# A decoder's first cross attention: another order of the work inside a step, and value products in pairs

## The chip, the cores and the metric

The kernel runs on all eight cores of one Trainium2 chip. Each core gets its own rotation of the eight sequences (slot 0 is its own), computes alone, and writes one sequence's result; there is no exchange between cores. The metric is the device time in microseconds (us) of the slowest core. TensorE is called PE here, VectorE DVE, ScalarE ACT, GpSimd POOL, SyncE SP.

## What is computed

A decoder of four layers on `x` (8 sequences of 56 tokens, width 128), with a context of 1500 rows of 128 for each sequence. Each layer is self attention or a scan, cross attention to the context, and a feed-forward part. The change is in layer 0's cross attention, and in a small way in those of layers 2 and 3. Layer 0's is, for each sequence (written out from the reference's projections, rotary positions and softmax):

```
q = rope(layernorm(x) @ Wq.T)            # 56 x 128, 8 heads of 16
k, v = split(ctx @ Wkv.T);  k = rope(k)  # 1500 x 128 each
out = softmax(q k.T / 4) v               # per head, over 1500 keys
x = x + out @ Wout.T
```

Layer 1's cross attention uses the Gram matrices of the contexts (context transposed times context), which are made along the way ("G" below).

## The kernel before

**Steps.** Each core does layer 0 for all eight sequences ("slots"). Cross attention runs in steps b = -1 (the head) to 8. Four sequences are in work at once: step b scores and sums slot b, finds the maxima of slot b + 1, turns the context of slot b + 3 into keys, and that of slot b + 1 into values. A step has 13 places (m = 0 to 12; "plan slots"). At each of the first twelve places PE does one *score unit* (four matmuls: 125 keys by 4 x 112 scores, `score_unit(m)`), ACT takes its exponential, and PE does a *pv unit* (`pv_unit`, eight f32 matmuls with 17 columns of values, in the trace 16 records) for an earlier place, LAG = 2 places behind.

**The other work of a place** is written out by hand in two strings, `X0_HEAD` for b = -1 and `X0_PLAN` for the other steps, places parted by `|`. The letters:

- T0 to T2: a third of the transposed context, high half by ACT (line 685), low half by POOL (line 711); waits for its load
- K0 to K2, R0 to R2: key products and turned key products of one third, three matmuls of 500 columns each; DVE multiplies each by its rotary table (line 704), POOL adds them (line 714)
- H0 to H2: high half of the keys by ACT (693), low half by POOL (717)
- V0 to V2: a third of the values, twelve matmuls; ACT copies them (689)
- G0 to G3, N0: the four parts of a Gram matrix, PE, in steps -1, 2 and 5, and its copy by ACT (696)
- DG0, SH0: the negated maxima on a diagonal (DVE 1043), one matmul that makes the shift row of them, and its copy into row 96 of the queries by ACT (960)
- F0: the gather matmuls and, on DVE, the division of the step before's output (1033)
- Q0, Q1: rotation and halves of the queries of slots 2 to 7, head only

`X0_MAXIMA` and `HEAD_MAXIMA` say how many of a step's twelve *maximum units* stand at each place: one matmul of 500 columns, and a maximum over them by DVE (line 1021). Two PSUM banks serve them, so PE can be two ahead of DVE. `ACT_LATE` and `DVE_LATE` put the letters named in them so many places later on that engine than on PE. Each engine walks the same places in order (`lead0`), and an engine that waits at one place does nothing of the next.

**SyncE** walks the steps too (`x0_sp`). Its issues wait in order: in step b the load of the transposed context of slot b + 4 (`load_ctxt`, after the T of slot b + 3), then the key halves of slot b + 3 out to memory (`keep_keys`, after H2 on POOL), six query loads, the key stack back in (`stack_keys`), and in some steps a context load or a wide load of weights:

```
if has_b:
    if 0 <= b < B - 4:
        load_ctxt(sp, b + 4)
    keep_keys(sp, b + 3)
    ...
    stack_queries(b + 3)
    stack_keys(sp, b + 3)
```

**Ahead of the head** PE does norm, query projections, two parts of the Gram matrix of slot 2, the 16 matmuls that stack the first queries (`QUERY_ROWS`), and the other two parts. `keep_clock(n, times)` issues so many matmuls of 256 columns that nobody reads.

**The later cross attentions** (`xo_pe`, layers 2 and 3) work on the core's own sequence in 24 places with the same pair of a score unit and a pv unit two places behind.

## Time and profile before

| | |
|---|---|
| median of 3 runs | 646.33 us (645.55 to 653.45) |
| the profiled execution | 650.99 us |
| its slowest core, first to last instruction | 649.2 us (core 3; the others 632.6 to 648.3) |
| PE, DVE, ACT, POOL busy on core 3 | 572.1, 355.6, 333.3, 162.9 us |
| mean granted clock of PE | 0.877 on core 3, 0.895 on core 2, 0.908 to 0.934 on the others |

The profile is one execution, and its numbers are those of core 3 where no other is named. A matmul's record runs to the end of its result, so that records overlap; the distance between two starts tells what a unit costs PE. The granted clock is a share of 2.4 GHz; 0.50 is the 1.2 GHz level. Idle time is put down to what released the engine.

### The profile page before, as it was taken

The page shows a single profiled execution, that of the slowest core. Times are in us where ns is not written, and L with a number is a line of the kernel's source. Part 1 is how long each engine was busy: PE and PEld are TensorE (multiplying, and loading weights), DVE is VectorE, ACT ScalarE, POOL GpSimd, SP SyncE. Part 2 cuts the span into 40 slices and gives each one's busy share as a digit, 9 for nine tenths or more (in the row PEclk, how much of TensorE's full clock was granted, in tenths as well). Part 3 has the DMA queues.
Part 4 walks back from the last instruction along what each step waited for, and adds up shares of the span by engine and source line. Part 5 has one row for each costly group of instructions (what it writes and reads, how often), then busy time and mean ns, then how long its engine had stood idle before and what let it go on. Part 6 is the DMA issues. An engine that isn't in the chain of part 4 may idle for free.

```text
span 649.2 us, 14130 instructions; the slowest of 8 cores (632.6 to 649.2 us)
## 1 busy us (share of the span) xinstructions
PE 572.1 (88%) x5983; PEld 375.2 (58%) x5983; DVE 355.6 (55%) x688; ACT 333.3 (51%) x630; POOL 162.9 (25%) x136
## 2 busy tenths in 40 slices
PE   3888988779999999999979788997878898899897
PEld 2344756435676567678447554444557577566565
DVE  1587442286746775622467923565466465663573
ACT  2222454133565455564965623996436556277363
POOL 1683330252554357800200001000035530000000
PEclk8777697566888888999998967999899998999999
DMA  8700176217467653751000001000921443400000
GB/s 240 238 29 2 48 128 168 49 76 167 132 213 233 171 125 102 203 173 40 22 2 2 2 1 33 1 2 0 295 109 48 51 50 48 51 3 1 2 2 3
DMA packets 14244, 52.97 MB, mean 82 GB/s; under 512 B 4444, under 2 KB 4700, under 8 KB 12902
## 3 DMA queue, kind: packets, MB, share of 16 engines
q1 hardware_dynamic: 14182, 52.07, 30.6%
q8 instruction: 47, 0.77, 0.5%
q14 instruction: 15, 0.12, 0.1%
HBM read 44.18 MB, written 7.89 MB: 80 GB/s over the span
## 4 chain that ended last, share of the span: by engine, by line
PE 56%; DVE 25%; ACT 9%; issue 4%; DMA 4%; POOL 1%; SPq 0%; DVEq 0%; ACTq 0%; POOLq 0%
PE PS L256 54%; DVE MX L1021 4%; DVE MX L2156 2%; DMA R<-ctx 2%; DMA W<-small 2%; DVE KS L704 1%; ACT R L1372 1%; ACT R L1380 1%; ACT RS L320 1%; PE PS L1332 1%; DVE PX L534 1%; DVE WB L1122 1%; ACT KS L1178 1%; DVE Z L555 1%; DVE PX L549 1%
## 5 line engine op out<-in xcount | busy, mean ns | idle before, releaser
L1021 DVE TENSOR_REDUCE MX<-PS 128x1 f32<-128x500 f32 x96 | 60.7, 673 | 31.4 <-PE PS L256 30.8
L256 PE MATMUL PS<-IDH 128*128 128x256 f16 x504 | 68.1, 278 | 0.0
L256 PEld LDWEIGHTS PS<-QS,KS 97*125 97x125 f16 (+1 forms) x480 | 47.4, 150 | 15.8 <-issue 3.5
L256 PEld LDWEIGHTS PS<-IDH 128*128 128x128 f16 x504 | 49.3, 102 | 11.1 <-issue 3.0
L256 PE MATMUL PS<-QS,KS 97*125 97x112 f16 (+1 forms) x480 | 51.7, 234 | 0.7 <-ACT QS L960 0.7
L714 POOL TENSOR_TENSOR KS<-KS 128x500 f32<-128x500 f32 x24 | 29.8, 1241 | 86.8 <-DVE KS L704 86.8
L256 PE MATMUL PS<-KS,QS 96*128 96x500 f16 (+1 forms) x120 | 47.2, 431 | 4.1 <-DVE QS L2151 1.6
L256 PE MATMUL PS<-QS,WB 128*128 128x448 f16 (+1 forms) x240 | 46.9, 315 | 0.0
L256 PE MATMUL PS<-KS 56*64 56x56 f32 (+3 forms) x616 | 33.6, 251 | 9.5 <-DVE KS L1695 2.3
L256 PEld LDWEIGHTS PS<-KS 64*64 64x64 f32 (+3 forms) x616 | 31.1, 162 | 16.8 <-ACT KS L1403 5.2
L704 DVE TENSOR_TENSOR KS<-PS,KS 128x500 f32<-128x500 f32 x48 | 31.3, 672 | 16.2 <-PE PS L256 15.9
L1861 POOL TENSOR_SCALAR WB<-WB 128x512 f32<-128x512 f32 x8 | 12.6, 1580 | 101.0 <-ACT DG L1849 82.0
L256 PE MATMUL PS<-R,WSO 128*128 128x500 f16 x126 | 36.8, 427 | 0.2 <-DVE R L1561 0.2
L256 PEld LDWEIGHTS PS<-QS,WB 128*128 128x128 f16 (+1 forms) x240 | 23.8, 121 | 20.8 <-issue 9.3
L256 PE MATMUL PS<-R 125*128 125x128 f32 (+2 forms) x202 | 31.7, 307 | 3.1 <-DMA R<-ctx 2.7
L2156 DVE TENSOR_REDUCE MX<-PS 128x1 f32<-128x500 f32 x48 | 30.3, 673 | 6.5 <-PE PS L256 6.4
L256 PEld LDWEIGHTS PS<-R 125*128 125x128 f32 (+2 forms) x202 | 28.1, 211 | 9.2 <-issue 7.7
L693 ACT ACTIVATE R<-KS 128x500 f16<-128x500 f32 x24 | 14.9, 620 | 34.8 <-POOL KS L714 34.8
L717 POOL TENSOR_TENSOR R<-KS,R 128x500 f16<-128x500 f32 x24 | 27.1, 1139 | 10.6 <-ACT R L693 10.6
L1200 DVE TENSOR_TENSOR KS<-KS 128x448 f16<-128x448 f32 x32 | 19.4, 623 | 18.1 <-ACT KS L1178 18.1
L312 ACT ACTIVATE SQ<-PS 128x224 f32<-128x224 f32 (+1 forms) x27 | 8.6, 321 | 39.2 <-PE PS L256 38.9
L256 PE MATMUL PS<-Z,WB 56*56 56x8 f32 (+2 forms) x268 | 20.7, 216 | 6.6 <-DVE Z L555 6.2
(373 smaller groups left out, 1176.2 us busy)
## 6 DMA issues: line engine op xcount, KB each, us to landing
KS<-k_halves SPq DMA_DIRECT2D x26, 375.0 KB, 7.3
k_halves<-R SPq DMA_DIRECT2D x10, 750.0 KB, 4.0
R<-ctxt SPq DMA_DIRECT2D x9, 750.0 KB, 13.6
R<-ctx SPq DMA_DIRECT2D x8, 750.0 KB
WB<-big SPq DMA_DIRECT2D x4, 1024.0 KB, 16.1
WB<-big SPq DMA_DIRECT2D x2, 1536.0 KB, 10.2
W<-small SPq DMA_DIRECT2D x1, 2280.5 KB, 12.8
WB<-k_halves SPq DMA_DIRECT2D x6, 375.0 KB, 6.4
```

Source lines behind the costliest of these rows:

```text
L256: return PE.matmul(out_, l, r, start=start, stop=stop, skip_group_check=skip)
L312: A.activation(part(name, SQ, h), centred(name, h), ACT.Square).then_inc(sem("square_ready"), 1)
L320: logs.append(mark("act_chain", A.activation(part(name, dst, h), variance(name, h), ACT.Ln, bias=bias, scale=scale)))
L534: link(dve, "dve_chain", V.tensor_reduce(m16, ps, AX.X, ALU.max))
L693: A.activation(KHL[:, 0, cut], KT[:, c, 0, :], ACT.Copy).then_inc(sem("k_high"), 1)
L704: V.tensor_tensor(KT[:, c, r, :], PS[:, n, 0:500], ROPE_K[:, r * SK + c * 500:r * SK + (c + 1) * 500], ALU.mult).then_inc(sem("k_free"), 1)
L714: G.tensor_tensor(KT[:, c, 0, :], KT[:, c, 0, :], KT[:, c, 1, :], ALU.add).then_inc(sem("k_whole"), 1)
L717: G.tensor_tensor(KHL[:, 1, cut], KT[:, c, 0, :], KHL[:, 0, cut], ALU.subtract).then_inc(sem("k_split"), 1)
L1021: V.tensor_reduce(MX[:, u1, c:c + 1], PS[:, MAX_BANKS[c % len(MAX_BANKS)], 0:500], AX.X, ALU.max).then_inc(sem("m_done"), 1)
L1200: V.tensor_tensor(HH[:, m % 4, 1, :], HW[:, m % 4, :], HH[:, m % 4, 0, :], ALU.subtract).then_inc(sem("l0f_low"), 1)
L1861: link(pool, "pool_chain", G.tensor_scalar(raw, raw, SPLIT_GAIN, None, ALU.mult))
L2156: V.tensor_reduce(MX[:, o, c:c + 1], PS[:, OWN_MAX_BANKS[c % 3], 0:500], AX.X, ALU.max).then_inc(sem("own_max"), 1)
```

## The change

- `X0_PLAN`: keys from place 0 (one product a place), values at 6 to 8, F at 9, Gram parts at 10 and 11, shift row at 12. T is replaced by U at places 9 to 11: the same two operations one slot further ahead (slot b + 4), not in steps 4 and later.
- `X0_MAXIMA`: one maximum unit a place, two at places 3 and 7, none from 10 on; the first of a place goes ahead of the score unit. The waits for the shift row stand in the first score unit, behind that first maximum.
- pv units in pairs: at odd places those of m - 3 and m - 2; the last two of a step at place 1 of the next. The same in `xo_pe`.
- V0's copy on ACT also waits for the last pv unit of the step before.
- The head: Gram parts of slot 2 move from ahead of it to place 10 of `X0_HEAD`, behind Q0, clock-keeping matmuls stand where they were, and the context load of slot 2 is issued behind the key stack of slot 1.
- PSUM banks of F0, R0, K1, R1, V2 are others; R is no longer late on ACT.

```diff
--- before.py
+++ after.py
@@ -87,18 +87,18 @@
 Q_HALF, K_HALF = (0, 0, 1), (0, 1, 0)
 STACK0, SHIFTROW = 3 * R0, 96
 
-X0_PLAN = "G0|G1 T0|G2 T1|G3 T2|N0||K0 R0|DG0 K1|R1 SH0 V0|K2 R2 H0|V1 H1|V2 F0 H2|"
-
-X0_HEAD = "T0 T1 T2|N0||K0 R0|H0|K1 R1|H1|K2 R2|Q0|DG0|SH0|Q1|H2"
-HEAD_MAXIMA = (0, 2, 2, 2, 1, 1, 1, 1, 2, 0, 0, 0, 0)
-
-X0_BANKS = {"F0": 2, "K0": 7, "R0": 2, "K1": 7, "R1": 1, "K2": 1, "R2": 2, "G0": 7,
-            "G1": 7, "G2": 7, "G3": 7, "V0": 7, "V1": 1, "V2": 7, "SH0": 2}
-
-ACT_LATE, DVE_LATE = {"V": 1, "H": 1, "R": 1}, {"F": 1, "T": 1}
+X0_PLAN = "K0|R0|K1|R1|K2 H0|R2|V0 H1|V1|V2 H2|F0 U0|DG0 G0 G1 U1|G2 G3 U2|SH0 N0"
+
+X0_HEAD = "T0 T1 T2|||K0|R0|K1|R1 H0|K2|R2 H1|Q0|G0 G1 G2 G3|DG0 N0|SH0 H2|Q1 U0 U1 U2"
+HEAD_MAXIMA = (0, 2, 2, 1, 1, 1, 1, 1, 1, 2, 0, 0, 0, 0)
+
+X0_BANKS = {"F0": 1, "K0": 7, "R0": 1, "K1": 2, "R1": 7, "K2": 1, "R2": 2, "G0": 7,
+            "G1": 7, "G2": 7, "G3": 7, "V0": 7, "V1": 1, "V2": 2, "SH0": 2}
+
+ACT_LATE, DVE_LATE = {"V": 1, "H": 1}, {"F": 3}
 MAX_BANKS, SCORE_BANKS = (0, 5), (3, 4)
 
-X0_MAXIMA = (2, 2, 2, 1, 2, 2, 1, 0, 0, 0, 0, 0, 0)
+X0_MAXIMA = (1, 1, 1, 2, 1, 1, 1, 2, 1, 1, 0, 0, 0)
 LAG = 2
 
 
@@ -840,8 +840,7 @@
                 mm(PS[:, QUERY_BANKS[n][0], cols], w("l0x_q"), Y[:, cols]).then_inc(sem("x0_ends"), 1)
                 mm(PS[:, QUERY_BANKS[n][1], cols], w("l0x_qr"), Y[:, cols]).then_inc(sem("x0_ends"), 1)
             read = {0: ("x0_split", 2), 1: ("q_stacked", 2), 2: ("q_stacked", 2), 5: ("x0_split", 1), 7: ("g_copied", 2)}
-            for c in (0, 1):
-                prep_pe(pe, "G", 2, c, 7, read)
+            keep_clock(5, 6)
             pe.wait_ge(sem("rest_in"), 16)
             pe.wait_ge(sem("x0_split"), 2)
             for g in range(G0):
@@ -851,8 +850,7 @@
                         last = mm(PS[r0:r1, 1 + g // 2, at_:at_ + 2 * S], QUERY_ROWS[:, rows_ + r0:rows_ + r1],
                                   QH[:, x, 0:2 * S])
             last.then_inc(sem("x0_ends"), 1)
-            for c in (2, 3):
-                prep_pe(pe, "G", 2, c, 7, read)
+            keep_clock(5, 4)
 
             def step(b, has_d, has_c, has_b):
                 u, u1 = b % 2, (b + 1) % 2
@@ -880,6 +878,10 @@
 
                 def score_unit(m):
 
+                    if m == 0:
+                        pe.wait_ge(sem("sh_copied"), b + 1)
+                    if m == 0 and b == 0:
+                        pe.wait_ge(sem("x0_split"), 3)
                     need(pe, "e_ready", b * KJ + m + 1 - len(SCORE_BANKS))
                     for g in range(G0):
                         last = mm(PS[0:KP, SCORE_BANKS[m % 2], g * 112:(g + 1) * 112].rearrange("p (h t) -> p h t", h=2),
@@ -914,21 +916,21 @@
                     mm(PS[:, n, 0:500], qs0(b + 1)[0:STACK0, g, :, :],
                        ks0(b + 1, STACK0)[:, g, third * 500:(third + 1) * 500]).then_inc(sem("m_ready"), 1)
 
-                if has_d:
-                    pe.wait_ge(sem("sh_copied"), b + 1)
-                if b == 0:
-                    pe.wait_ge(sem("x0_split"), 3)
                 for m, (maxima, other) in enumerate(lead0(b)):
+                    if has_c:
+                        for c in maxima[:1]:
+                            max_unit(c)
                     if has_d and m < KJ:
                         score_unit(m)
 
-                    if m < LAG and b > 0:
-                        pv_unit(b - 1, KJ - LAG + m)
-                    elif LAG < m < KJ and has_d:
-                        for k in ((0, 1) if m == LAG + 1 else (m - LAG,)):
+                    if m == 1 and b > 0:
+                        for k in (KJ - 2, KJ - 1):
+                            pv_unit(b - 1, k)
+                    elif m % 2 and m > 1 and has_d:
+                        for k in (m - 3, m - 2):
                             pv_unit(b, k)
                     if has_c:
-                        for c in maxima:
+                        for c in maxima[1:]:
                             max_unit(c)
                     for kind, c in other:
                         if {"V": has_c and has_d, "F": b > 0, "K": has_b, "R": has_b, "G": b in G_SLOT, "SH": has_c}.get(kind, False):
@@ -955,6 +957,8 @@
                     for kind, c in other:
                         if kind == "T" and has_b:
                             prep_act(act, kind, b + 3, c, None)
+                        if kind == "U" and has_b and b < B - 4:
+                            prep_act(act, "T", b + 4, c, None)
                         if kind == "SH" and has_c:
                             act.wait_ge(sem("sh_ready"), b + 2)
                             A.activation(QUERY_STACKS[(b + 1) % 3][SHIFTROW:SHIFTROW + 1], PS[SHIFTROW:SHIFTROW + 1, bank0(kind, c), :],
@@ -966,6 +970,8 @@
                                      ).then_inc(sem("e_ready"), 1)
                     for kind, c in other:
                         if kind == "V" and has_c and has_d:
+                            if c == 0:
+                                need(act, "p_ready", b * KJ)
                             prep_act(act, kind, b + 1, c, bank0(kind, c))
                         if kind == "H" and has_b:
                             prep_act(act, kind, b + 3, c, bank0(kind, c))
@@ -1071,6 +1077,8 @@
                     for kind, c in other:
                         if kind in ("T", "R", "H") and has_b:
                             prep_pool(pool, kind, b + 3, c)
+                        if kind == "U" and has_b and b < B - 4:
+                            prep_pool(pool, "T", b + 4, c)
                     if m in (4, 10):
                         for n in range(6):
                             if PROJ_SPLITS[n] == (b, m):
@@ -2092,8 +2100,9 @@
                 if m % PER_QUARTER == 0:
                     pe.wait_ge(sem("own_shifted"), QUARTERS * o + m // PER_QUARTER + 1)
                 score_unit(m)
-                if m >= LAG:
-                    pv_unit(m - LAG)
+                if m % 2 and m > 1:
+                    for k in (m - 3, m - 2):
+                        pv_unit(k)
                 for c in own_maxima(m):
                     max_unit(c)
                 if m % PER_QUARTER == PER_QUARTER - 2 and m < OWN_UNITS - PER_QUARTER:
@@ -2367,8 +2376,8 @@
             sp.wait_ge(sem("scratch_out"), 16)
             stack_keys(sp, 0)
             keep_keys(sp, 1)
+            stack_keys(sp, 1)
             load_ctx(sp, 2)
-            stack_keys(sp, 1)
             x0_sp(sp)
 
             sp.wait_ge(*x_is(2))
```

## Rows read from the trace of the kernel before

**Rows 1.** The chain that ended last, core 3, in order of time: start us, us, what.
```profile
101.94 14.77 DMA R<-ctx
```

**Rows 2.** Timeline, core 3 TensorE, head: start, us, operation, idle before it.
```profile
111.92 2.20 PE L256 MATMUL PS<-Y,W 128*128 128x112 f32 x8 [0.29 <-DVE Y L348]
116.84 2.46 PE L256 MATMUL PS<-R 125*128 125x128 f32 x12 [2.71 <-DMA R<-ctx]
119.24 3.59 PE L256 MATMUL PS<-QH,W 128*64 128x112 f16 x16
...
125.48 1.04 PE L256 MATMUL PS<-KS,QS 96*128 96x500 f16 x2
...
140.56 0.42 PE L256 MATMUL PS<-DG,SEL 128*128 128x512 f16 x1 [3.51 <-DVE DG L1043]
```

**Rows 3.** Timeline of core 7's TensorE in the head.
```profile
119.34 2.90 PE L256 MATMUL PS<-R 125*128 125x128 f32 x12 [6.35 <-DMA R<-ctx]
```

**Rows 4.** Windows of core 3: busy us of each engine, granted clock, DMA share, GB/s.
```profile
142.00:144.00 2.00, 2.00 (x11) 1.05 (x9) 1.22 (x2) 1.69 (x4) 1.64 (x2) 0.50 0.28 86
...
156.00:158.00 2.00, 2.00 (x31) 1.14 (x26) 1.97 (x4) 0.29 (x1) 1.24 (x1) 0.81 0.99 215
```

**Rows 5.** Timeline of core 3's ScalarE: shift copy, first exponentials of steps 0 and 7.
```profile
141.01 0.59 ACT L960 ACTIVATE QS<-PS 1x512 f16<-1x512 f32 x1 [3.56 <-PE PS L256]
...
142.37 0.54 ACT L965 ACTIVATE XC<-PS 125x448 f32<-125x448 f32 x1
...
285.10 0.54 ACT L965 ACTIVATE XC<-PS 125x448 f32<-125x448 f32 x1 [0.15 <-PE PS L256]
```

**Rows 6.** Timeline of core 0's TensorE, full clock, step 3.
```profile
213.65 0.91 PE L256 MATMUL PS<-WSO,R 128*125 128x128 f16 x12
214.39 0.39 PE L256 MATMUL PS<-QS,KS 97*125 97x112 f16 x4
214.71 0.39 PE L256 MATMUL PS<-PX,VA 125*17 125x56 f32 x16
215.03 1.44 PE L256 MATMUL PS<-R,WSO 128*128 128x500 f16 x6
216.31 0.39 PE L256 MATMUL PS<-QS,KS 97*125 97x112 f16 x4
...
223.69 0.39 PE L256 MATMUL PS<-XC,VA 125*17 125x56 f32 x16
223.90 0.38 PE L256 MATMUL PS<-SQ,VA 125*17 125x56 f32 x16
```

**Rows 7.** Waits of core 3's weight loads from 141 to 262: us in total, times, longest.
```profile
PEld PS L256 <- DVE MX L1021: 6.8, 17, 0.5
```

**Rows 8.** Timeline of core 3's ScalarE, a context conversion (T) in step 2.
```profile
187.88 0.62 ACT L685 ACTIVATE WB<-R 128x500 f16<-128x500 f32 x1 [0.89 <-DMA R<-ctxt]
```

**Rows 9.** Timeline of core 3, SyncE's DMA issues and one GpSimd low half.
```profile
107.10 1.25 SPq L783 DMA_DIRECT2D KS<-k_halves  x3
...
150.21 0.63 SPq L723 DMA_DIRECT2D R<-ctxt  x1
167.72 0.34 SPq L734 DMA_DIRECT2D k_halves<-R  x1
...
174.27 0.78 SPq L723 DMA_DIRECT2D R<-ctxt  x1
...
142.32 1.13 POOL L717 TENSOR_TENSOR R<-KS,R 128x500 f16<-128x500 f32 x1 [2.46 <-ACT R L693]
```

**Rows 10.** DMA issues in three stretches; minimum, median, maximum to landing of line 723.
```profile
R<-ctxt SPq DMA_DIRECT2D x1, 750.0 KB, 15.3
...
R<-ctxt SPq DMA_DIRECT2D x1, 750.0 KB, 13.6
...
R<-ctxt SPq DMA_DIRECT2D x1, 750.0 KB, 10.4
...
DMA to landing us min/median/max: 4.3/13.8/18.7
```

## The prediction

> **What bounds the kernel now.** I read the cores first: the slowest, core 3, takes 649.2 us of the profiled execution's 651.0 (1.8 lie around the span), against a median of 646.3. Then the chain that ended last: in the layer-0 cross attention it is TensorE (PE) nearly throughout, with one large piece that is none, 14.8 us of a context load [rows 1]. The PE timeline tells what that piece is. The query projections start at 111.92; the Gram unit behind them waits 2.71 us for the load and runs at 116.84, the query stacking follows at 119.24 (3.59 us), a second Gram piece, and the first maximum only at 125.48; the shift matmul comes at 140.56 after 3.51 us of idling [rows 2]. Cores with a faster clock wait longer for the same load: core 7 6.35 us [rows 3]. After the idle gap the granted clock is 0.50, the 1.2 GHz level, and stays there till about 154; it is back up when the first key products (six matmuls of 500 columns) have been issued [rows 4].
>
> The steps themselves: from the copy of the first shift row (141.01) the first exponential of step 0 comes at 142.37 and that of step 7 at 285.10 [rows 5]. The eight such starts on core 3 lie 23.9, 20.2, 23.2, 20.7, 20.8, 17.6 and 16.3 apart. Steps 0 to 4 are PE work back to back. From the starts on a core at full clock a value product unit (V) costs 0.74, a score unit (S) 0.32, a value-probability unit (pv) 0.32 before anything else but 0.21 before another pv, a key unit (K or R) 0.64, so a maximum, one such matmul, 0.21 [rows 6]. What PE waits for inside the steps is VectorE's maxima, 6.8 us in the six steps from 141 to 262 on core 3 [rows 7].
>
> **The head.** No Gram unit stands ahead of the query stacking any more, ten clock-keeping matmuls do, and these wait for nothing. Queries are ready for stacking 2.0 us after 111.92, as VectorE's five small operations take that long behind the projections. The 16 stacking matmuls took 3.59 at half clock [rows 2]; at 0.81 some 2.2, so they end at 116.1, and with the copy of the stacks behind them (0.5 and a start) the first maximum runs near 116.9 instead of 125.48: 8.6 us earlier, 7.3 if the stacking stays at half clock. From there the head is VectorE's: twelve maxima, six key products, the rotation and the diagonal, 15.1 us to the shift matmul before [rows 2] and not less now. The four Gram pieces now stand where PE idled 3.51 us. The two pairs of them cost 2.46 and 2.93 [rows 2], 5.4 in all at half clock and 3.2 at 0.81, against about 2.6 of VectorE work (the last maximum, rotation, diagonal) that hides them: 0.5 us is late, 2.5 at worst. Their load is issued behind the second key stack, at 108.4 (107.10 and the issue's 1.25 [rows 9]) instead of 101.94, took 14.8 then [rows 1], and is due by 124; they run after 128. Head: 8.1 us gained, bounds 5 and 8.6.
>
> **PE's work in a step.** Six pairs of pv instead of one save five times 0.11, as the row of 0.21 against 0.32 shows [rows 6]; with switches at 0.81 clock 0.6 a step. The spreading puts one maximum in nearly each slot; a slot with a maximum and a key unit is 1.3 us of VectorE against 1.2 to 1.9 of PE, so the 6.8 us of waits, 1.1 a step, should go [rows 7]. The two later cross attentions have eleven more pairs each: 22 times 0.11 is 2.4 us, with a score-bound PE there too (zero if ScalarE's 0.54 per unit were the limit; the unit period before was 0.69 to 0.86, so it is not). Step 7 gives another 0.55.
> Against the pairing speaks the Trainium skill, "TensorE: Matmul & The Clock Gate", section "The mechanism": weight loads overlap matmuls in flight only when the row group differs. All pv matmuls use all the rows, so by that a pair saves nothing, and some 6 us of the sum would go; the trace's 0.21 for the second of a pair does not agree.
>
> **ScalarE, and what PE waits for next.** The high halves of the transposed context (T) leave slots 1 to 3 and become U in slots 9 to 11, one slot batch ahead; the shift row moves from slot 8 to slot 12, and the next step's first score waits for its copy. ScalarE does, in order from U0: U0 0.62, exponential 9 0.54, V2 and H2 (priced as U0 by their size) 0.6 each, U1 0.62, exponential 10 0.54, U2 0.62, exponential 11 0.54, then the shift copy 0.59 [rows 5, 8]. That is 4.7 us to the copy's start and 5.3 to its end. PE has behind score 9 a pv pair (0.53), F, scores 10 and 11, a pair and the shift, about 2.3, plus one maximum of the next step. So even with all data there PE idles about 2.1 us at the end of steps 1 and 3 on core 3 (2.8 on a core at full clock), 1.1 in step 4, which has no U, and 0.7 in 5 and 6, the bare way of a shift row through ScalarE. In step 2 the Gram pieces (3.2 us) fill it.
>
> **The context load is the new wait.** U0 blocks ScalarE until the load of the slot has landed, and exponentials 9 to 11 and the shift copy are queued behind it. SyncE issues that load at the start of the same step, behind the last step's key halves, six query loads and key stack. In step 0 of before it was issued at 150.21, 9.2 us after the shift copy at 141.01 [rows 5, 9], and landed 15.3 later [rows 10]: 24.5. Nothing in the change moves it relative to that copy. ScalarE wants it at about 16 to 18. So U0 starts at 24.5, and the next shift copy at 24.5 + 4.7 = 29.2.
> From one landing to the next goes a loop: U0, exponential, V2 and H2 2.4, the low half on GpSimd 1.1, key halves to load issue 174.27 - 167.72 = 6.55, landing 13.6 behind a wide weight load [rows 9, 10]: 23.7. With it load 5 lands at 48.2 and load 6 at 72.0, and the copies of steps 1 and 2 start at 52.9 and 76.7. Load 7 has no wide load before it (0.5 less to issue, landing 10.4 [rows 10]) and lands at 92; ScalarE wants it at 93. Step 3 then costs 20.7 - 1.1 - 0.6 + 2.5 = 21.5 (copy at 98.2), step 4 20.8 - 1.7 + 1.0 = 20.1, step 5 16.0. Step 6 by its units is 12 maxima 2.5, 12 scores 3.8, six pairs 3.2, three V 2.2, the rest and the stall 1.9: 13.6. First exponential of step 7: 98.2 + 20.1 + 16.0 + 13.6 + 1.3 = 149.2 after the copy, where it was 285.10 - 141.01 = 144.1 [rows 5]: 5.1 us lost. If the 7.5 us that PE idles in step 0 also let the clock fall, the step behind has its key units in slots 0 to 5 now, so it should be back early.
>
> **The sum**, core 3: -8.1 head + 5.1 steps - 0.55 step 7 - 2.4 later attentions = -5.95 us, so 645.0 against 651.0. A core at full clock gains more in the head (core 7: 3.6 more, by its wait [rows 3]) and loses about 8 in the steps, net 7; the slowest core stays the slowest. On the median: 646.3 - 5.9 = **640.4**. Edits with one answer: waits moved into the first score unit, other PSUM banks, V0's wait for the last pv of the step before (done six slots earlier) cost nothing; the cover is PE's own order.
>
> **Rivals.**
> *The load is in time.* Then U0 starts where ScalarE gets to it: copies near 21, 42.5, 65, steps 3 to 6 as above: 137.7 instead of 149.2, total -17.5, 629. For it: alone on the queues such a load takes 4.3 us [rows 10]. Against it: 15.3 and 13.6 with the same neighbours as now [rows 10], and in step 2 of before ScalarE had to wait 0.89 us for it two slots into the step [rows 8]. Which holds is seen in the first landing of the steps. The Trainium skill, "DMA: Bandwidth & Descriptors", section "Anatomy of one DMA — SWDGE (gpsimd) path", gives about 2 us and the bytes by 436 GB/s, 3.8 us for these 750 KB, by which this rival would be the forecast. The trace's landings are three to four times that.
> *Even ScalarE's tail is hidden*, the spreading works as named: another 7 to 9, 620. It needs U and H to fit between exponentials where PE has 2.3 us of work, which the durations deny.
> *Slower: the half clock.* Place: the start of steps 1 to 4, after PE idled 2 to 7 us. Price: step 0 of before, which ran at 0.50 after 3.51 us of idling [rows 2, 4], took 23.9 where the next took 20.2 with 0.9 more work: 4.6 a step. Steps 1 and 2 hide half of it under the load; 2 + 2 + 4.2 + 4.6 and a cold Gram in the head make +8.8 against before: 655. It decides from the third such step on; with one or two the gain of the head is only eaten (646). Against it: the clock rose with the first key units, and these now come first. The Trainium skill, "TensorE: Matmul & The Clock Gate", section "Why this matters for your kernels", has the rule behind this rival, that idle gaps between bursts send the clock back to its half; the trace agrees in the gap of 3.51.
> *Nothing left:* landings two or three us later in each of three turns of the loop, 645 to 649.
>
> **Chances.** Forecast 0.45 (635 to 645), load in time 0.22 (626 to 634), all hidden 0.05, nothing left 0.15, half clock 0.13 (648 to 656). The unknown costs (head 5 to 8.6, landings 2 us either way in three turns, tail 1 us in two) make 634 to 649 for the forecast alone; range for eight in ten 627 to 650. A measurement here tells about 2%, 13 us, from no change: faster than 633.4 has 0.27, slower than 659 0.03.
>
> **What the profile after would show.** First maximum near 117 on core 3 and no wait for the context load in the head; Gram pieces in PE's gap before the shift. ScalarE idle before U0 with the load as its releaser, some 7 us in step 0, 3 to 4 in steps 1 and 2, near none in 3; PE waiting for the shift copy at each step's start; shift copies of steps 0 to 2 near 29, 53 and 77 us after the head's. VectorE's maxima gone as PE's releaser. pv pairs 0.21 apart. Wrong would make it a load that lands within 16 us of the shift copy, or a clock at 0.50 over more than four us of steps 1 to 3.

## The result, and the profile after

The changed kernel takes 661.6 us in the median of four runs (654.6 to 664.7) against 646.3: 1.0188 of before, 95% interval 1.0123 to 1.0252. Forecast were 640.4 and a range up to 650. The ratios here and below leave out disturbed executions, in which one die's cores ran longer at a lower clock or the whole took over 1.5% more than the fastest, so they are not the quotients of the medians; the profiled execution, 664.7 us, is one that is left out, and run 2 below shows the same falls of the clock in one that isn't. The view of the cores says already that the loss isn't even; each line has a core's span and the mean granted clock:

```profile
core 3: 640.0 us, clock 0.897
...
core 5: 662.9 us, clock 0.882
```

Core 3, the slowest before at 649.2, gained 9 us; core 5 went from 641.7 to 662.9. I cut each core's span at VectorE's additions into X, which end the layers' halves. This is the addition ahead of layer 3's cross attention and the one that ends it, first after, core 5 (start, duration):

```profile
608.21 0.21 DVE L2285 TENSOR_TENSOR W<-W,PS 128x56 f32<-128x56 f32 x1 [0.52 <-PE PS L256]
...
652.31 0.28 DVE L2196 SCALAR_TENSOR_TENSOR W<-PS,W 128x56 f32<-128x56 f32 x1 [0.52 <-PE PS L256]
```

and before, core 3:

```profile
602.91 0.21 DVE L2276 TENSOR_TENSOR W<-W,PS 128x56 f32<-128x56 f32 x1 [0.52 <-PE PS L256]
...
638.52 0.28 DVE L2187 SCALAR_TENSOR_TENSOR W<-PS,W 128x56 f32<-128x56 f32 x1 [0.52 <-PE PS L256]
```

From end to end that is 44.2 us after and 35.7 before. Cut in this way on all cores, the stages are (us, mean of the eight, one profiled execution each):

| stage | before | after |
|---|---|---|
| layer 0 cross attention, head (to the first shift copy) | 34.7 | 24.7 |
| layer 0 cross attention, steps (from that copy) | 150.9 | 159.9 |
| layer 2 cross attention | 35.3 | 38.0: five cores 33.7 to 34.9, cores 1, 5, 7 43.5 to 43.6 |
| layer 3 cross attention | 35.7 | 43.8: all cores 43.4 to 44.2 |

The mean of the steps before holds cores 2 and 3, which ran them at a granted clock of 0.84 (155.6 and 157.1 us) where the other six had 0.94 to 0.96 (149.1 in the mean).

So the head gained 10 us, the steps lost 9 of it (10.8 against those six cores), and the later cross attentions, for which the prediction had counted 2.4 us of gain, lost 8.5 each on the slowest core. Windows of two us of core 5 in layer 3 show why; columns: busy us of TensorE (PE), its weight loads, VectorE, ScalarE, GpSimd, then the granted clock, DMA share, GB/s:

```profile
618.00:620.00 2.00, 1.70 (x16) 1.06 (x14) 0.96 (x3) 0.38 (x1) 0.00 (x0) 1.00 0.00 0
620.00:622.00 2.00, 1.87 (x17) 1.12 (x16) 1.48 (x3) 1.19 (x3) 0.00 (x0) 1.00 0.00 0
622.00:624.00 2.00, 1.80 (x23) 1.07 (x23) 2.00 (x4) 0.99 (x2) 0.00 (x0) 0.73 0.00 0
624.00:626.00 2.00, 2.00 (x17) 1.44 (x20) 1.92 (x5) 0.99 (x3) 0.00 (x0) 0.50 0.00 0
...
648.00:650.00 2.00, 2.00 (x29) 1.03 (x22) 0.63 (x1) 1.12 (x1) 0.00 (x0) 0.50 0.03 8
650.00:652.00 2.00, 1.36 (x38) 0.98 (x38) 0.98 (x3) 0.00 (x0) 0.00 (x0) 0.94 0.00 0
```

The clock falls from 2.4 to 1.2 GHz at 622 to 624 and stays there for 26 us, through a loop in which PE is busy throughout, until the clock-keeping products behind the loop. On this core it fell behind no longer pause in the loop than one of 0.20 us, as PE's timeline of its first places shows (start, duration, operation, idle before it):

```profile
619.83 0.44 PE L256 MATMUL PS<-QS,KS 66*125 66x112 f16 x4
620.11 0.59 PE L256 MATMUL PS<-KS,QS 66*128 66x500 f16 x2
620.53 0.38 PE L256 MATMUL PS<-QS,KS 66*125 66x112 f16 x4
620.75 0.89 PE L256 MATMUL PS<-KS,QS 66*128 66x500 f16 x2
621.48 0.39 PE L256 MATMUL PS<-QS,KS 66*125 66x112 f16 x4
621.84 0.38 PE L256 MATMUL PS<-KS,QS 66*128 66x500 f16 x1
622.42 0.39 PE L256 MATMUL PS<-KS,QS 66*128 66x500 f16 x1 [0.20 <-DVE MX L2165]
622.64 0.39 PE L256 MATMUL PS<-QS,KS 66*125 66x112 f16 x4
622.96 0.58 PE L256 MATMUL PS<-XC,VA 125*17 125x112 f32 x8
```

The same places before, core 3, at a clock of 1.00 throughout:

```profile
614.52 0.44 PE L256 MATMUL PS<-QS,KS 66*125 66x112 f16 x4
...
616.17 0.39 PE L256 MATMUL PS<-QS,KS 66*125 66x112 f16 x4
616.48 0.39 PE L256 MATMUL PS<-XC,VA 125*17 125x112 f32 x8
...
617.34 0.39 PE L256 MATMUL PS<-QS,KS 66*125 66x112 f16 x4
617.65 0.39 PE L256 MATMUL PS<-SQ,VA 125*17 125x112 f32 x8
```

There the first value product runs 1.96 us behind the first score product, in place 2. After, places 2 and 3 hold none ahead of the pair, which comes 3.13 us behind. That was the theory to test.

Layer 0 answers to the rows of before one by one. On core 3 the cross attention starts 5.6 us earlier in this execution (101.1 for 106.7), which is no part of the gain. In its head the first maximum comes at 111.95, the Gram pieces stand ahead of the diagonal and wait for nothing ([rows 2] had 125.48 and a wait of 2.71), and the shift product at 126.93:

```profile
111.95 0.99 PE L256 MATMUL PS<-KS,QS 96*128 96x500 f16 x2
...
123.41 2.84 PE L256 MATMUL PS<-R 125*128 125x128 f32 x24
126.93 0.38 PE L256 MATMUL PS<-DG,SEL 128*128 128x512 f16 x1 [0.68 <-DVE DG L1049]
```

In the steps the new waits are these. ScalarE on core 3, the first shift copy (127.34, against 141.01 in [rows 5]), the next U with the load as its releaser, and the next shift copy:

```profile
127.34 0.59 ACT L964 ACTIVATE QS<-PS 1x512 f16<-1x512 f32 x1 [0.78 <-PE PS L256]
...
151.31 0.62 ACT L685 ACTIVATE R<-R 128x500 f16<-128x500 f32 x1 [5.70 <-DMA R<-ctxt]
...
155.26 0.59 ACT L964 ACTIVATE QS<-PS 1x512 f16<-1x512 f32 x1
```

and PE on core 3, its three largest pauses in steps 0 to 6:

```profile
131.02 1.41 PE L256 MATMUL PS<-R,WSO 128*128 128x500 f16 x3 [2.60 <-POOL R L711]
...
152.41 0.68 PE L256 MATMUL PS<-QS,KS 97*125 97x112 f16 x4 [4.30 <-ACT SQ L969]
...
261.01 0.47 PE L256 MATMUL PS<-RS,VA 125*17 125x56 f32 x11 [4.53 <-issue]
```

Around such pauses the clock fell, which on this core it did before only at the start of step 0. Windows of core 3, columns as above:

```profile
150.00:152.00 2.00, 0.00 (x0) 0.00 (x0) 0.00 (x0) 0.69 (x2) 0.00 (x0) 0.50 0.10 42
...
158.00:160.00 2.00, 2.00 (x39) 1.39 (x38) 1.20 (x2) 0.54 (x1) 0.00 (x0) 0.55 0.44 30
...
178.00:180.00 2.00, 2.00 (x10) 1.01 (x10) 0.25 (x1) 0.54 (x1) 1.64 (x2) 0.50 0.70 226
```

In the rest of step 0 and in steps 1 and 2 it is at 0.50 from 149.6 to 159.8 and from 176.9 to 183.7, and it falls again in the pause of step 6. Over the steps the mean granted clock is 0.90 on the eight cores, against the 0.94 to 0.96 of the six cores of before.

The chain that ended last (core 5) now runs through the loop of key store and context load, where the head's one load stood before [rows 1]:

```profile
133.95 3.77 DMA k_halves<-R
139.51 15.71 DMA R<-ctxt
158.53 3.68 DMA k_halves<-R
164.15 13.50 DMA R<-ctxt
187.38 14.25 DMA R<-ctxt
...
268.45 4.26 issue
```

### The profile page after: what moved, and what is told of

Its sections match the earlier page's. It is cut to its first block, busy times and chain, and to the rows that moved or that the text cites. A ratio compares the mean times of both kernels' runs of the same rounds, so it can differ in the third digit from the quotient of the medians.

```text
span 662.9 us, 14156 instructions; the slowest of 8 cores (640.0 to 662.9 us)
## 1 busy us (share of the span) xinstructions
PE 567.2 (86%) x5993; PEld 380.8 (57%) x5993; DVE 350.5 (53%) x688; ACT 332.4 (50%) x630; POOL 162.3 (24%) x136
## 4 chain that ended last, share of the span: by engine, by line
PE 49%; DVE 21%; ACT 11%; DMA 10%; issue 6%; SPq 1%; POOL 1%; ACTq 0%; DVEq 0%; POOLq 0%
PE PS L256 48%; DMA R<-ctxt 7%; DMA W<-small 2%; DVE MX L2165 2%; DMA k_halves<-R 1%; ACT RS L320 1%; ACT R L1380 1%; ACT R L1388 1%; DVE WB L1130 1%; DVE PX L534 1%; DVE PX L549 1%; PE PS L1340 1%; DVE MX L1027 1%; DVE KS L704 1%; ACT KS L1186 1%
## 5 line engine op out<-in xcount | busy, mean ns | idle before, releaser
L1027 DVE TENSOR_REDUCE MX<-PS 128x1 f32<-128x500 f32 x96 | 63.5, 674 | 50.4 <-PE PS L256 49.8
L256 PEld LDWEIGHTS PS<-QS,KS 97*125 97x125 f16 (+1 forms) x480 | 54.2, 174 | 30.2 <-issue 7.9
L256 PE MATMUL PS<-IDH 128*128 128x256 f16 x514 | 70.4, 280 | 0.0
L256 PE MATMUL PS<-QS,KS 97*125 97x112 f16 (+1 forms) x480 | 57.3, 260 | 9.8 <-ACT SQ L969 5.0
L256 PE MATMUL PS<-KS,QS 96*128 96x500 f16 (+1 forms) x120 | 52.2, 447 | 5.0 <-DVE MX L1027 2.3
L256 PE MATMUL PS<-KS 56*64 56x56 f32 (+3 forms) x616 | 32.1, 241 | 9.5 <-DVE KS L1703 2.3
L256 PEld LDWEIGHTS PS<-KS 64*64 64x64 f32 (+3 forms) x616 | 29.6, 154 | 16.9 <-ACT KS L1411 5.2
L2165 DVE TENSOR_REDUCE MX<-PS 128x1 f32<-128x500 f32 x48 | 30.6, 675 | 16.2 <-PE PS L256 15.2
L256 PEld LDWEIGHTS PS<-R 125*128 125x128 f32 (+2 forms) x202 | 26.7, 209 | 4.9 <-issue 4.5
L1208 DVE TENSOR_TENSOR KS<-KS 128x448 f16<-128x448 f32 x32 | 19.4, 623 | 18.2 <-ACT KS L1186 18.2
L256 PE MATMUL PS<-KS,WB 128*128 128x448 f16 x96 | 24.1, 361 | 2.1 <-DVE KS L1208 2.1
```

Of the source, the lines that this page charges most:

```text
L256: return PE.matmul(out_, l, r, start=start, stop=stop, skip_group_check=skip)
L1027: V.tensor_reduce(MX[:, u1, c:c + 1], PS[:, MAX_BANKS[c % len(MAX_BANKS)], 0:500], AX.X, ALU.max).then_inc(sem("m_done"), 1)
L1208: V.tensor_tensor(HH[:, m % 4, 1, :], HW[:, m % 4, :], HH[:, m % 4, 0, :], ALU.subtract).then_inc(sem("l0f_low"), 1)
L2165: V.tensor_reduce(MX[:, o, c:c + 1], PS[:, OWN_MAX_BANKS[c % 3], 0:500], AX.X, ALU.max).then_inc(sem("own_max"), 1)
```

## The experiments

Each run's ratio is to runs of the kernel before on the same chip. "Filled" means with clock-keeping products at the start of the loops of layers 2 and 3 (run 6). The stages are means of the eight cores in one profiled execution; "fell" counts the sixteen cases (two later cross attentions, eight cores) with a granted clock of 0.69 to 0.72 and 43.4 us or more. Executions of the same layer-0 code lie within 1.8 us of each other in the steps (3, 5, 6; before, 2; changed, 1, 10), but 8 and 9 lie 2.8 apart: a difference of that size in one pair of runs proves nothing by itself.

| kernel | ratio (95%) | layer 0: head + steps | layer 2, layer 3 | fell |
|---|---|---|---|---|
| before | 1 | 34.7 + 150.9 | 35.3, 35.7 | 0 |
| changed | 1.019 (1.012 to 1.025) | 24.7 + 159.9 | 38.0, 43.8 | 11 |
| 1 changed, later pairs undone | 0.998 (0.995 to 1.001) | 24.8 + 158.2 | 35.6, 35.8 | 0 |
| 2 before, later pairs alone | 1.015 (1.009 to 1.021) | 34.9 + 150.7 | 39.1, 39.0 | 8 |
| 3 before, head alone | 0.984 (0.979 to 0.989) | 25.6 + 150.5 | 35.6, 35.7 | 0 |
| 4 = 1, context load earlier | 0.986 (0.978 to 0.993) | 24.9 + 148.7 | 35.6, 36.0 | 0 |
| 5 = 3, later pairs from place 5 | 0.995 (0.989 to 1.001) | 25.7 + 151.2 | 34.2, 37.7 | 3 |
| 6 = 3, later pairs, filled | 0.987 (0.982 to 0.992) | 25.6 + 149.4 | 35.0, 34.7 | 0 |
| 7 changed, all pairs undone | 1.017 (1.009 to 1.026) | 24.9 + 161.1 | 35.9, 35.8 | 0 |
| 8 = 4, weight load later | 0.982 (0.973 to 0.990) | 24.5 + 144.6 | 35.8, 36.1 | 0 |
| 9 = 8, later pairs, filled | 0.975 (0.968 to 0.982) | 24.8 + 147.4 | 34.7, 34.6 | 0 |
| 10 changed, filled | 0.995 (0.991 to 0.998) | 24.7 + 159.8 | 34.5, 34.6 | 0 |
| 11 = 3, layer-0 pairs | none | 25.6 + 147.7 | 35.6, 35.8 | 0 |
| 12 = 9, weight load later still | 0.988 (0.982 to 0.993) | 25.0 + 143.3 | 34.7, 34.6 | 0 |

**1, the later pairs undone.**
```
-                if m % 2 and m > 1:
-                    for k in (m - 3, m - 2):
-                        pv_unit(k)
+                if m >= LAG:
+                    pv_unit(m - LAG)
```


> The changed kernel with one edit undone: in the loops of the cross attentions of layers 2 and 3 one value product of 128 columns follows each score product, two units late, as in the kernel before; everything in layer 0 stays as changed. Theory A (pairs of value products in these two loops let TensorE's granted clock fall to its lower level and stay there): both stages go back to about 35.7 us at a granted clock near 1.00 on all cores, against 43.5 us at 0.69 where the clock fell; on the slowest core one to two stages of some 8 us come back, so the time falls from 661.6 to 645 to 648 us. Theory B (the loss is in layer 0's cross attention and the later loops' clock is a consequence of it): the later stages still show 0.69 on most cores and the time stays above 655 us.

648.4 us, and no stage fell. Theory A holds for the size: 13 us come back. The rest of the change gives nothing (0.998).

**2, the same edit the other way, on the kernel before.**

> The kernel before with one edit of the change alone: the value products of the cross attentions of layers 2 and 3 go in pairs of units, from the fourth unit on; layer 0 is untouched. Theory A: the layer-3 stage on all cores and the layer-2 stage on some show a granted clock near 0.69 and last 43.5 us in place of 35.7; the time rises from 646.3 to 654 to 662 us. Theory B (the loss comes from layer 0): both stages at 34.5 us and full clock, time 643 to 645 us.

655.8 us; the clock fell in layer 2 on cores 0, 2, 3, 4 and in layer 3 on cores 4 to 7. Theory A again: these pairs alone, with layer 0 untouched, make a kernel slower. Where the clock held, the stages took 33.7 and 34.4 us for 35.0 and 35.7.

**3, the head alone.**
```
-X0_HEAD = "T0 T1 T2|N0||K0 R0|H0|K1 R1|H1|K2 R2|Q0|DG0|SH0|Q1|H2"
-HEAD_MAXIMA = (0, 2, 2, 2, 1, 1, 1, 1, 2, 0, 0, 0, 0)
+X0_HEAD = "T0 T1 T2|||K0|R0|K1|R1 H0|K2|R2 H1|Q0|G0 G1 G2 G3|DG0 N0|SH0 H2|Q1"
+HEAD_MAXIMA = (0, 2, 2, 1, 1, 1, 1, 1, 1, 2, 0, 0, 0, 0)
...
-            load_ctx(sp, 2)
             stack_keys(sp, 1)
+            load_ctx(sp, 2)
```
The clock-keeping products take the old places of the Gram parts, as in the change.

> The kernel before with the change to layer 0's head alone: its order of work and of maxima, the products of G of slot 2 moved to its place 10, clock-keeping products in their old places, and the stacking of keys ahead of the load of the context. Steps 0 to 7 and the later layers stay as before. The prediction's step (head 8.1 us shorter, bounds 5 to 8.6) expects the first score copy of step 0 on core 3 near 127.5 us in place of 141.0, of which some 5.6 us are an earlier start of the stage. If the steps after it then wait for the same transposed context loads, 3 to 7 us of it are given back in steps 0 to 2: 640 to 645 us. Rival (all of the gain is eaten by those loads): 646 us.

638.1 us, better than expected: the head is 9.1 us shorter and the steps give nothing of it back (150.5 against 150.9). In the old order the context load isn't needed until the next step's start. One part of the change, alone, brings more than was forecast for the whole.

**4, the context load one step ahead** (on 1).
```
-                    if 0 <= b < B - 4:
-                        load_ctxt(sp, b + 4)
                     keep_keys(sp, b + 3)
+                    if b < B - 5:
+                        load_ctxt(sp, b + 5)
```


> The kernel of the first run of this batch (later loops with single value products) with one more edit: SyncE issues the transposed context load of five slots ahead right behind the copies of keys of the step before, in place of four slots ahead at the start of the next step. If the waits of ScalarE for these loads (6.9 us the longest on core 5) are time on the path, steps 0 to 2 of layer 0 shorten by 5 to 10 us in sum: 636 to 642 us. Rival (the loads take 13 to 15 us since they share the queues with others, and an earlier issue only moves the wait to the untransposed loads or the key copies): within 2 us of the first run.

639.4 us, the steps 9.5 us shorter. The waits of core 0 from 126 to 284 (us in total, times, longest) lose one line and its consequence. In 1:

```profile
ACT R L685 <- DMA R<-ctxt: 12.5, 3, 7.3
...
PE PS L256 <- ACT QS L964: 7.7, 8, 2.0
...
PE PS L256 <- ACT SQ L969: 6.2, 3, 3.9
```

In 4 the line of the load and the one of SQ are gone, and the shift copy's stays:

```profile
PE PS L256 <- ACT QS L964: 8.1, 8, 1.9
```

The rival (the wait only moves) is out. What the edit gives back is the wait and the clock behind it together: the mean granted clock of the steps is 0.90 in 1 and 0.93 in 4.

**5 and 6, what lets the clock fall.** Both on 3. In 5 places 2 and 3 keep one value product each and pairs begin at place 5:
```
-                if m >= LAG:
+                if m in (2, 3):
                     pv_unit(m - LAG)
+                elif m % 2 and m > 4:
+                    for k in (m - 3, m - 2):
+                        pv_unit(k)
```
In 6 the pairs are those of the change, and the first four places get two clock-keeping products each:
```
                if m % 2 and m > 1:
                    for k in (m - 3, m - 2):
                        pv_unit(k)
+                if m < 4:
+                    for _ in range(2):
+                        mm(PS[:, 7, 256:512].rearrange("p (a n) -> p a n", a=2), IDH[:, :], bc(IDH[:, :].unsqueeze(1), 128, 2, 128))
```


> The kernel before with the changed head of layer 0 (as in the run of the head alone, 638.1 us) and the pairs of value products in the cross attentions of layers 2 and 3, but with places 2 and 3 of these loops as before: one value product each, pairs from place 5 on. Theory A1 (the clock falls since the first four places hold fewer products than before: place 2 had one and now has none): the clock stays at 1.00 in both loops, each lasts 34 to 34.5 us in place of 35.7, and the time is 635 to 637 us. Theory A2 (the pattern of single and double places itself lets the clock fall, wherever it begins): both or one of the stages at 43.5 us and 0.69 on several cores, 646 to 654 us.

> As the run before in this batch, but with the pairs as the change has them and two clock-keeping products (128 by 256, about 0.11 us each) in each of the first four places of the loops. Theory A1 (too little work in the first places lets the clock fall): clock 1.00, stages of 34.5 to 35.5 us, 636 to 638 us. Theory A2 (the pattern itself): 0.69 and 43.5 us on several cores, 646 to 654 us.

6 gave 640.2 us and no fall, as A1 said, though it forecast 636 to 638. 5 gave 644.7 us, between the two theories: no fall in layer 2, but cores 2, 3 and 4 fell in layer 3, later in the loop, as the windows of core 3 show (its loop begins at 593.44), with PE's pause in the second of them:

```profile
596.00:598.00 2.00, 1.71 (x20) 0.96 (x19) 1.93 (x5) 1.06 (x3) 0.00 (x0) 1.00 0.00 0
598.00:600.00 2.00, 1.56 (x22) 1.08 (x23) 1.56 (x3) 1.00 (x3) 0.00 (x0) 0.66 0.00 0
```
```profile
598.44 0.28 PE L256 MATMUL PS<-DG,SEL 128*128 128x256 f16 x1 [0.73 <-DVE DG L2165]
```

So neither theory holds alone: the clock falls in 8 of 16 cases in run 2 and 11 in the changed kernel, and pairs with nothing missing ahead of them let it fall too (3 of 16). These 22 falls come at two places. Twelve (seven in the changed kernel, five in run 2) come 3.0 to 3.4 us behind the loop's first score product, as on core 5 above. The other ten (four, three, and all three of run 5) come 5.2 to 5.4 us behind it, just after PE's wait for the first diagonal. That wait is 0.73 us in run 5 and 0.54 to 0.55 in the changed kernel and run 2, and it was 0.31 before. Core 0 of the changed kernel in layer 3, then core 3 of the kernel before:

```profile
602.47 0.28 PE L256 MATMUL PS<-DG,SEL 128*128 128x256 f16 x1 [0.54 <-DVE DG L2173]
```
```profile
619.52 0.28 PE L256 MATMUL PS<-DG,SEL 128*128 128x256 f16 x1 [0.31 <-DVE DG L2164]
```

**10, the changed kernel with these fills**, the direct test.

> The changed kernel as it stands with one addition: two clock-keeping products in each of the first four places of the loops of the cross attentions of layers 2 and 3; pairs and all else stay. Theory A1 (these sparse places let the clock fall): no stage at 43.5 us, both at 34.5 to 35.2 us, and the time falls from 661.6 to 645 to 648 us. Rival (another part of the change lets the clock fall, and the filled run kept it only with the old steps of layer 0): at least one of the stages at 0.69 on several cores, over 652 us.

643.2 us, 0.995: sixteen products of 0.11 us take the whole loss away. Core 5 where the other falls came, and its wait for the diagonal:

```profile
604.00:606.00 2.00, 1.84 (x29) 1.18 (x27) 1.93 (x5) 0.87 (x2) 0.00 (x0) 1.00 0.03 8
```
```profile
606.17 0.28 PE L256 MATMUL PS<-DG,SEL 128*128 128x256 f16 x1 [0.32 <-DVE DG L2176]
```

With the windows laid on the loop's first score product, the kernels compare like this (PE's busy time of each 2 us, on cores that entered the loop at a clock of 1.00):

| kernel | 0 to 2, 2 to 4, 4 to 6 us | wait for the diagonal | fell |
|---|---|---|---|
| before, 1, 3, 4, 7, 8, 11 | 1.87, 2.00, 1.69 | 0.31 | 0 of 112 |
| changed, 2 (cores that have not fallen yet) | 1.87, 1.80, 1.46 | 0.54 | 19 of 32 |
| 5 | 1.87, 2.00, 1.27 | 0.73 | 3 of 16 |
| 6, 9, 10, 12 | 2.00, 1.87, 1.68 | 0.32 | 0 of 64 |

So the pairs leave PE idle for 0.2 us more in the second window and 0.2 us more in the third, and the fills bring the first four us back to 3.87 of 4.00 and the third window to 1.68, about what they were. The early falls are all in the kernels with 3.67 of 4.00, the late ones all where the wait for the diagonal is 0.54 or 0.73 us. Busy time and waits move together here, so no run separates them, and why some cores fell and others with the same rows did not stays open.

**7 and 11, pairs in layer 0.** 7 undoes them in the spread order, 11 adds them to the old order:
```
-                    if m == 1 and b > 0:
-                        for k in (KJ - 2, KJ - 1):
-                            pv_unit(b - 1, k)
-                    elif m % 2 and m > 1 and has_d:
-                        for k in (m - 3, m - 2):
-                            pv_unit(b, k)
+                    if m < LAG and b > 0:
+                        pv_unit(b - 1, KJ - LAG + m)
+                    elif LAG <= m < KJ and has_d:
+                        pv_unit(b, m - LAG)
```


> The changed kernel with all pairs undone: in layer 0 and in the later cross attentions one value product of a unit per place, two units late; the spread order of maxima and preparations stays. It is compared with the run in which only the later pairs are undone (0.998 of before; layer 0's cross attention 183 us in the mean of the cores, 176 us with the head alone). If layer 0's loss of 7 us lies in the spread order (waits for the transposed context loads, for the third of GpSimd's splits in step 0, and the fetch gap in step 6), the stage stays at 181 to 186 us and the time at 646 to 650 us. Rival (the pairs in layer 0 cost clock or waits too): the stage falls to 176 to 179 us and the time to 638 to 642 us.

> The kernel with the head alone changed (638.1 us, layer 0's cross attention 176 us in the mean of the cores) and the value products of layer 0 in pairs, as the change has them, but with the old order of maxima and preparations. In the spread order pairs took 3 us off the stage (183 against 186 us). If pairs are worth the same in the old order: 173 us and 634 to 637 us. Rival (there the places are set by the preparations, so that a pair meets the score products later and adds a wait): 177 to 180 us and 639 to 643 us.

7 took 657.5 us, over its forecast, with steps of 161.1 (the stage as forecast, 186.0); 11 took 639.0, with steps of 147.7. Pairs are worth 2.9 us in the spread order if 7 is set against 1 (161.1 to 158.2), but 1.2 and 1.3 against the changed kernel and 10, whose layer 0 is the same (159.9, 159.8). In the old order they are worth 2.8 against 3 (150.5), and 1.7 and 3.5 against 6 and 5. That is no larger than the scatter; that all signs are the same and that the rows stand 0.21 apart speaks for a small gain. Neither rival (a loss of clock, an added wait) shows. 7's time is 2% over that of 1; its profiled execution is only 2.9 us over (651.5 against 648.6), and what lengthened the others stays open. With pairs in both, the spread order costs 10.5 to 12.2 us of the steps (158.2 to 159.9, less 147.7); that is the large term.

**8 and 12, the pause with nothing waited for.** SyncE issues the large weight load of step 6 one step later, and in 12 two (`2 * KJ`):
```
-                sp.wait_ge(sem("s_ready"), b * KJ)
+                sp.wait_ge(sem("s_ready"), b * KJ + KJ)
```


> The kernel of the earlier transposed context loads (0.986 of before) with one more edit: SyncE issues the large weight load of step 6 only when the scores of step 6 are done, about 12 us later, and with it what stands behind it in its queue. In that kernel TensorE stands for 4.3 to 4.5 us in step 6 on 7 of 8 cores with nothing waited for that the profile shows, while the DMA engines are over 90% busy. If that gap is TensorE's instruction fetch behind these transfers, it goes, and its clock loss with it: 4 to 6 us, 633 to 636 us. Rival (it is no fetch behind this load): the gap stays and the time is within 1 us of 639.4.

> As the first run of this batch, but the large weight load of step 6 is issued one step later still, when the scores of step 7 are done. With the load at the end of step 6 the gap of TensorE with nothing waited for moved from step 6 to step 7 and was 2.0 to 3.5 us on all cores. If it is instruction fetch behind this load, no gap over 1.9 us is left in steps 6 and 7: 2 to 3 us off layer 0's cross attention, 630 to 632 us, unless the feed-forward layer then waits for the weights. Rival: the gap stays in step 7.

8 took 634.5 us, as forecast. In the changed kernel all eight cores pause for 4.3 to 5.1 us in step 6 (the row of 4.53 above), the releaser being "issue"; in 4 seven do. With the load one step later the pause is in step 7 and 2.0 to 3.5 us long, core 0 of run 8:

```profile
267.51 0.27 PE L256 MATMUL PS<-RS,VA 125*17 125x56 f32 x1 [3.47 <-issue]
```

Issued behind the scores of step 7 no such pause of over 1.9 us is left in these two steps on any core, and the steps are the shortest of all, 143.3. The pause moves with the load. The load alone doesn't make it: it is issued in step 6 before as well, where no such pause is over 1.6 us (2.3 in run 3), and in 7, where two cores of eight have one over 1.9 (3.3 and 3.5 us). That it is PE's instruction fetch is argued, by the instruction queue's packet among the data in that stretch (core 3, changed kernel, 254 to 262: packets, MB, share of the engines) and by PE having its operands:

```profile
q1 hardware_dynamic: 253, 1.69, 89.9%
q8 instruction: 1, 0.02, 1.0%
```

But 12 pays it back: the late context loads stand behind the weights in SyncE's queue, and the feed-forward layer waits for them, 4.8 to 7.4 us on every core. Core 3:

```profile
286.73 2.50 PE L256 MATMUL PS<-R 125*128 125x128 f32 x10 [7.18 <-DMA R<-ctx]
```

The layer takes 162.7 us for 154.6 in 9, and 12 ends at 640.0.

**9, all repairs together.**

> The run with the earlier transposed loads and the later weight load (0.982 of before) with the pairs of the later cross attentions put back, and two clock-keeping products in each of their first four places. If these products hold the clock here as they did behind the head alone, both stages last 34 to 35 us in place of 35.8 and 36.1: 1 to 2 us less, 632 to 634 us. If the clock falls all the same, 43.5 us in a stage and over 640 us.

632.8 us, 0.975 of before: the fastest of the study, ahead of both kernels. Layer 0's code is that of 8; its steps took 147.4 us for 144.6, which is the scatter named above and makes the price of the pause 1.3 to 4.1 us (148.7 of run 4 less 147.4 and 144.6).

## Why the prediction was wrong

**The step that failed** is the last term of the sum: "22 times 0.11 is 2.4 us, with a score-bound PE there too". The term itself is right where the clock held: 33.7 and 34.4 us for 35.0 and 35.7, 2.6 together. But the slowest core measured +8.5 and +8.5. Of the 21 us between 640.4 and 661.6 this is 19.4. I asked for ScalarE's limit in these loops and not for the clock, which stood at 0.50 for some 26 us in each of the two.

**The rival of the half clock** held in part where it was put, and its large loss came elsewhere. It was put behind PE's pauses at the starts of steps 1 to 4. There the clock did fall on core 3 behind two of them, and the sign that was named for being wrong, a clock at 0.50 over more than four us of steps 1 to 3, showed: 4.5 us in step 1 (shift copy 155.26, back at 159.8) and 6.7 in step 2 (177.04 to 183.7). The rival had said that one or two such steps only eat the head's gain (646), and run 1, 0.998 of before, fits that. What the clock cost there apart from the waits no run prices, as run 4 takes away some of both. The rest came in the later loops, which the rival did not look at. Its row against was that the clock rose with the first key units; there is no key unit in these loops, whose products are all small, and once fallen the clock stayed low over 26 us of a busy PE. Its range, 648 to 656, was short of the time, and it had 0.13. The Trainium skill, "TensorE: Matmul & The Clock Gate", section "Why this matters for your kernels", from which it took its rule, ties the fall to idle gaps between bursts. In the steps the trace agrees (pauses of 4.3 and 2.0 us). In the later loops the longest wait before a fall was 0.20 us in twelve cases and 0.54 to 0.73 in ten, and the trace decides.

**The head.** Forecast -8.1 (5 to 8.6). On core 3 the stage's start to the first shift copy went from 34.3 to 26.2: -8.1. In the mean -10.0, as cores with a faster clock waited longer for the load [rows 3], which the prediction had said for core 7. Right.

**The context load.** Forecast: U0 24.5 us behind the shift copy; measured 151.31 - 127.34 = 24.0. The next shift copies were to come 29.2, 52.9 and 76.7 us behind the first; they came 27.9, 49.7 and 73.4. ScalarE idled 5.7 us in step 0 on core 3 and 6.9 on core 5. Run 4 priced the loop, with the clock behind its waits, at 9.5 us. Right, and it excludes the rival in which the load is in time.

**ScalarE's tail.** Forecast stalls of 2.1, 2.1, 1.1 and 0.7, twice; the waits for the shift copy sum to 7.6 us in eight times on core 3, the longest 2.0. Right in sum; at the ends of steps 1 and 3 they were 2.0 and 1.9, in step 4 0.6 and not 1.1. VectorE's maxima as releaser fell from 6.8 [rows 7] to 2.2. By the rule that the prediction weighed (the Trainium skill, "TensorE: Matmul & The Clock Gate", section "The mechanism") a pair of value products saves nothing; the later stages, 1.3 us shorter each where the clock held, don't agree.

**Steps 3 to 6** were off one by one. Steps 3 and 4 took 17.6 and 16.3 on core 3 where 21.5 and 20.1 were forecast: the old lengths were carried over less the stalls, and the unit sum (made for step 6 alone) wasn't tried on them. These lengths, 20.7 and 20.8, were also those of a core at a granted clock of 0.81: core 0, at 1.00, took 18.9 for each. Step 6 took 19.7 for 13.6, and 12.9 to 13.1 with its pause gone (runs 8 and 9): the sum was right, the pause unseen. The 2.6 us for GpSimd's halves in step 0 were unseen too: the spread order puts the key product first, while the halves that it reads were moved to the head's end. In all core 3's first exponential of step 7 lies 144.6 us behind the shift copy, 0.5 more than before and not 5.1. On core 0, which before ran the steps at a mean clock of 0.95, it went from 135.4 to 144.3, 8.9 more, and in the mean the steps lost 9.0, near the 8 forecast for such a core. Errors of both signs cancelled there (step 6 forecast 6.1 too short, steps 3 and 4 together 7.7 too long), so that the sum came near is in part luck. The claim that the slowest core stays the slowest failed: core 3's clock was low in that one execution, and in the executions of the kernel before that were taken beside run 1 it took 630.3 to 652.2 us.

## What to carry to other kernels

A reorder that takes work away from a loop of small products can cost more by TensorE's clock than its best term saves: look at the granted clock of the stage in every edit, also where the engine's waits are a few tenths of a us, and try a few clock-keeping products at the loop's start. Time a composite change part by part: here the head was worth 1.6%, the later pairs cost 1.5%, and the spread order ate the head's gain until the load that it made urgent was issued a step ahead. When a stretch gets faster, ask which large transfer it now runs under. Take the lengths of a sum from a core whose clock is the usual one.

## What the runs showed that I had not expected

- The clock fell to 1.2 GHz with PE busy 1.87 and 1.80 of 2.00 us and no pause over 0.20 in the stretch (twelve cases), or behind a wait of 0.54 to 0.73 us (ten), and stayed there with PE busy 2.00 of 2.00 for 26 us of products of 112 and 500 columns. It came back within 2 us once the dense clock-keeping products ran.
- Two of these products (0.11 us each) in four places held it in 64 of 64 cases, where the same pairs without these products fell in 8 and 11 of 16.
- PE can pause for 4 to 5 us in the middle of a unit with all operands there, while large loads fill the queues. The pause moves and goes with the load, but needs more than the load: with single value products in the same order six of eight cores have none over 1.9 us.
